# Other orders of interleaving in a fused cross-attention block: the strings that merge six stages of work

## The edit

All of the strings of `ORDERS` but no other line are replaced by others. Each letter still occurs as often in all, but the shared letters are spread differently over the iterations (the first string has 20 M instead of 24) and all are merged differently within them. The operations, their tiles and their waits are the same. The diff, cut to the first three iterations and the last:

```diff
--- before.py
+++ after.py
@@ -68,56 +68,56 @@
 
 
 ORDERS = (
-    "sssppspsssssMMspssMMpMMMspMMMsMMMMMMQTMMppMMMMMsM",
-    "MMMMMssMpsMMsQTSSMSMSMSSMopMSpSVSSVSMSMSMSpMMSSVMMSSusMSSOVSMMSSMVSSQToVMMSSsMMSSpSMMVMSSMpSMMVS"
-    "MMpMMSSMOSMQsSTSVMSMSSMMVSSMMsMSSMsMMpusMMSSVMSMVMoMQsSSuTOsSSMMVSMMSSMsSMSMVMMSSMSMSMSSMMVMMuSS"
-    "QVTSOSMSMoSM",
-    "msSMVSMMVMSMSMSMSMSMSMSMSMSMVQSppTSVOMupSSMVMSSMMSpMmSSMMmpMSSMVMMpMSSMVMMSSpQsOssTVSmMMSSMSuMSp"
-    "MSMSMmSVSSosMMVmSSMMuSmMSSMMmMMQSSVTomSSsOMsMVMSxSMMVMM",
-    "SScuMSMSMSSMMVMSMSssMSMSQVTSSMSMSMSMSooMVMMSScOMSMcVMSScuMMSmccSSMVMSSccMMocSSpQVcSSOTVpSMScMScM"
-    "ScSpVSSMMcccSpSMSMVmMSMpMSSMMpMMmcVMMcQpTVcOSmMSMcpSSMMcSMMScSmVMMSScMSSMmVcuMSSMocMoSmMScMSMVSQ"
-    "cTVMMOcSSMMcumSSMMcmSMMSV",
...
-    "cillooccgccccccfcccmcmlclcccckcllcmccmmlmccclmlmllccmllcclxlcllldgiglggkgggeggggglgkfllkkggkgggg"
-    "lggkjgglggkgggkgdkkkikjlkkkjjjjkkjkkjjekjjjjjjlkjjjjjkkjjkfjjjkj",
+    "sssppsssspMMspsMMsMpMMssMsMMMMMMMMQpTsMMsMMpp",
+    "MMsMMsMMsMMsMMMSMQSSTppSSuMMSSVpSSMMVSMSMSMSMSpSMSVMMSSsSSMMVOSMSMSMSVQTSSVMMSSsMMSSpMMVMSSMpuMM"
+    "VSSMMpMMSSOMSMQsSSTVMMSSMSMVMMsSMMsMMSSsMoMSSVMSSMVMuSSMQsSTsOMMSSVMSMSoMSsSMMVMSMSMSMSp",
+    "MSSMMVMMQoSSVTOSSMMSopSMSMuVSMMVMMSSMSMsoSMSMSMSMmSMSMVSQTpSVOMSSMpVMSSMMSpMMSmSMpMSSmMVSMMspSMS"
+    "MVMMSQupTOVSmMpMSSMSMuSMSMsSMSVSSmMMmVSSMMSSMSMumMSsssSMMVQSTmMMVMSMSOMSSMMssVMSSMMSSMSMSMSMVMMS"
+    "SQmsVxTSSM",
+    "MVMMSSMScMSMoSccSMMOScoSuuVMSSMccSMVMSSMccSpMSoMcSQVcSSTVpOScSMMSccSMSpmVSSMMcSopSMSccMVSmmMMpMS"
+    "MScMpMMVMcMQppTOcSVmMSMcSMSMcuSMSMcSMSMcVmSMMScSmMSMVcMSMSmMScMQSVTSVcoMMOSScSSMMcmMMcSSMMVMSSMV"
+    "SMMSSMSMum",
+    "SlMSMQdcxiSeVTVMpMSSMMMSMSMlSfMSMSMccOSSMMlucVcSSMMlloocSSocVSMMScQcVSTluScScSMMSlpSScOVcMMSlSSV"
...
+    "ccoofcclkmcccccccmccllclccclccccmcmlmlcccmlmlmmllccgllxccllkcdllggilgeglgglgglggfggkgggllkggggkg"
+    "gkkggglgkgggkgkkljjdikkkkkjejkjjkjkjjjjkjjkjfjkkjjjjjjkjkjjljkj",
 )
```

More of the change, by code:

```diff
@@ new lines @@
+    "MScMpMMVMcMQppTOcSVmMSMcSMSMcuSMSMcSMSMcVmSMMScSmMSMVcMSMSmMScMQSVTSVcoMMOSScSSMMcmMMcSSMMVMSSMV"
+    "SMMSSMSMum",
+    "SlMSMQdcxiSeVTVMpMSSMMMSMSMlSfMSMSMccOSSMMlucVcSSMMlloocSSocVSMMScQcVSTluScScSMMSlpSScOVcMMSlSSV"
+    "McpMSSlSSMVpcSSMMlpMMmSlcMcVSMcmlcSSMmpMMcQlpTcMMpSlOScVSMuMlMMSScVcVcmSMMSlSSmMMlSmSMMlSMMSmcSS"
+    "MMVVQcOTlMMmMlcumSMMloSScMlSMSMclMMSdSVSoMMSxlSMSMVMMQilSSl",
+    "TVcSMMOVMMSSMSMSMlSMSMSMScocMMlSSlVccSMMllSMcfSMceSVVQScuTSclcSSMMScSulSVcmSMcpMOpSlccScSVpSMMSl"
@@ new lines @@
+    "pSSoMMVuclMMcSplMMcSVclpMMmScMMQlSTcpSSMMplSSMMOcVSMlSSMmMcoVVcMMlSSmMMlMMlSmMMcSmllSMmQSSclTVMM"
+    "SSmSSMMcVMMScOlMMSSmcMuSSMVlMMSSlMSMVMMxdQlSSTiVSl",
+    "cMSMSMSMcSSOMMVMSMSeMulcSSMMVSllMocScMSMllcSSVScMSMcSQcSfVTlSSccMSMSlcSSVpMcOMpSlSSMoVcpmMmomSSl"
+    "cMSSVSpcSMMlMMSuplMVVcSMMlcpMOMQuloSScTpSSMMclMMuScVScSMMlMMSScVcSMMlcSmMpMSSlSmcSMMmlMoMSQmlTcO"
+    "VVMMSlmMMSScMMlSSMclSMMmcdlSSMMVMSlSMSMVxSMMQlTiSSVlSfOe",
+    "MMVcMMSSMSMSMSlMSMSlpccMoSSMVMlSccMMSSlSluuVcSMMcSSQmcVTcSlSMcMcSSlSSVOpccMMSlSSpccVMMSSlSScMpMV"
@@ new lines @@
+    "VcMMSSlMMcSmplSVScMMlSMomMOpQlcSTpSSMMlSSMMcVSScMMlpMMSScVcMSlMMuclSSmmMMcSSlMmScoMlMolVVQTmSSlM"
+    "MmMMcuOSMMclMMSScmMMlSSVMSSMdVMSMlSSMMQxllTSi",
+    "VcSMMVMSMMSlMlSMSMSeMcOSScfMMuloVSMccSSMlSSlMVccSSMMcSSQcVmTSlccSSMMSlVSppccOSMMSlSSVcccMMSSmpul"
+    "MSSVcpSMMlMucpScMMlMMVScSlMMQplTSSplMMSScVoOmMSSMpclSSMoMcVVcMlSSmmSSuMMlSSMMlmcMSMlMcmlSMMVVQTc"
+    "SSlMMmMMcomSSOMMclSMMcMSSMxVMMldSlSMSMVMMQlSSlTiVSe",
+    "MMcSSMSMlSMSfcMSuMVMSOcSMMSlluVSMMSccSMSMllScMMSoSVVccQSScTlSScMScSMlSVccSMMOpSplccpSSMVSMSlpScM"
@@ new lines @@
+    "MVcmulMMScSpcSMMlcSVMMSlMMmmpQlSSppTlooSMMcVcOSSMMlSSMMcVcVMMlMMcSSMlmMMSSlSSmMMmlMQcSSmcTVSlMMm"
+    "MMSSlMcVMMOSSmclMMcMSSMxVludMeMSlSMSVSSMMQlTSSl",
+    "ciVMSMlSuccMSMoSVSMSMSMSMSMflOScSMMoVlSMcSMScMllSMMccSVVQScSTlScScMSMSlSSppVOMMccSlSSVccpMMSSmlp"
+    "MScMVcSSMlMpMclMVcuMSSlMMcSpSMQcSTlpmMSMlOuopSScMMVlmMMSScVucVMMlScmScMMlSSmMMmlMMSmSMcSMlQTmllS"
+    "MMVVSSMMcSoSMMclSSMMOmlcMSSMVMSdxMlSMSMVSMMSQoilTSSlVS",
+    "MfMVMMOSSceMSMSMSMoSMccSlSMMVSlMlcSSMcuSMllSMmcVMcSQVcSScTSlcScSMuSMlVSpccSMMOpSloSSMpVMSSlcccSM"
@@ new lines @@
+    "MpVlMMplSSmVcMMlSSMMpcSMSMQlTSmcpScMlMScVSMMOSclSSMMcVVcSSmMMclMcMlMSmSlMupmSMlMSmMScMQlVVTmoMMS"
+    "ScuMSMlSSOcMMlMSSMcMMVmlSMMSlSMSMVMdMSxSQlTSSieVSMMVOMMSSMl",
+    "llcSMMMcSMSMcVMSSlccMMSSllMSSVcSSfMMVcuQcTcSSlMMoccSSlSSOVcucMMSlcMMSSSolMMSSVcclMMSScVSScMmmMlM"
+    "MSScSlMMVSSmcQlSSTcVSScOmMMoSSmlMMSmcuVVcSMMSmcMlSSMMmcSMSmlMMoluSMMlMSMSQlTVVSlcMlSSMMcSMMclSMM"
+    "cMlOSSMMVMMSSlMSxdMVMMQll",
+    "TScViMlSMcSSMMoVMSMSMSMOcSSMeMVMSMSllcMcSMSllSSMMQccfoSVuSSVTlSSccMSMSlVSccMMSSlucSMOcMSSlccSVSM"
@@ new lines @@
+    "MlMMSSVccSmSMcmMlMcVSMlMuMSSSclSScVmOSSmQTmolMMSScVVSmMMcMSSmMMcSSMlmmSMMcVSMMlMMlxMMSQlScTlloSc"
+    "MMSSlMcVMMcSlMOMSSlcMMSSVuMSSMlMSSMMoVMMdQll",
+    "cSTSccVSiMOMVeMolSlMSMfSMMSMSMSMcSSMMlmVSMMcclclSSMMucQVcSSoVTSSlccSMMSlVSOccuMMSSlSScMMcSlSVMcS"
+    "MlSSMMcVSScmMMlMmSSMcSlVMuMSSclSScOVSQSmmTSSlcVSSMMlSSMMcVmcMlSSMMmScSMlMMlMMucmMMllMMcQOVVTlSSM"
+    "mMcMSMSclMMcSSMMdVolSMMSSMSMlSSMMVSxMoMQlTSSil",
+    "VSMMVMMSSMMSMOeSMSMcclSSMMlclSVcMMSclMMSfMlQoccSSVVuuTSScclSMSScSMclmSVScOcMMSlSScccMMSulmSMSVMl"
@@ new lines @@
+    "SSMmMcVSScMMlSScMMVlMMSSSclScVocSSmQTmOSSlMMcVcVmMMSSmMlMMSSmoSScMMlmMMlMMlMlMSScMlQOVVxTclSSMMc"
+    "SSMMclMMScSdMeMlSVSMMSSMSuMlMSSMVMMiQll",
+    "TSSccVMMSSMSMSMfSooMSclOMlSMlVMSMVMSMuSccMSSMcllSScMMVcSQcSVTlSSccSMMSlmSOcVcMMSSomlcSVSSMMlMSSM"
+    "VccclcSSMMclSSVcMSSlSScVmSSmMMmOSSlSmcVMMSSlMSScQVVcTmlSmSSclSSmllcllcSSlcSlcxVOSScoSSdlVSSlSSVS"
+    "SeliSSlVOV",
+    "ccoofcclkmcccccccmccllclccclccccmcmlmlcccmlmlmmllccgllxccllkcdllggilgeglgglgglggfggkgggllkggggkg"
+    "gkkggglgkgggkgkkljjdikkkkkjejkjjkjkjjjjkjjkjfjkkjjjjjjkjkjjljkj",
```

## The computation

```python
x = attention(ln(x), ln(x), Wq1, Wkv1, Wo1, bo1) + x      # 16 heads of 16, 1024 keys, scale 64**-0.5
x = attention(ln(x), context, Wq2, Wkv2, Wo2, bo2) + x    # 154 keys
x = geglu_ff(ln(x), Wff1, bff1, Wff2, bff2) + x           # 256 -> 2 x 1024 -> 256
# then one head of 256 over the same context:
x = softmax((x @ Wq.T + bq) @ (ctx @ Wk.T + bk).T) @ (ctx @ Wv.T + bv) + x
```

## The kernel as it stood

| | |
|---|---|
| time, median of 3 | 1597.35 us (1594.31 to 1599.98) |
| profiled execution, time | 1594.31 us |
| its span | 1592.5 us |
| granted TensorE clock, mean | 0.988 |
| TensorE busy (matmuls) | 1517.4 us, 95% |
| TensorE weight loads | 991.7 us, 62% |
| VectorE | 1100.5 us, 69% |
| ScalarE | 942.4 us, 59% |
| GpSimd | 251.9 us, 16% |

### Profiler output for the unedited kernel

The page is one execution under the profiler, slowest core; times in us unless marked ns, Lnnn a source line. Parts: engine busy times, 40 slices in busy tenths (PEclk is TensorE's granted clock), DMA queues, the critical chain, the costliest instruction groups (busy, mean ns, idle before and its releaser), DMA issues.

```text
span 1592.5 us, 33034 instructions
## 1 busy us (share of the span) xinstructions
PE 1517.4 (95%) x12449; PEld 991.7 (62%) x12449; DVE 1100.5 (69%) x2269; ACT 942.4 (59%) x1928; POOL 251.9 (16%) x347
## 2 busy tenths in 40 slices
PE   6899999999999999999999999999999999998887
PEld 5554545575767657575766757566665657575666
DVE  4567786858677686867768696777778686853443
ACT  4265776656667565665657565665656556674343
POOL 2210322021212011121202111101011010012110
PEclk9899999999999999999999999999999999998999
DMA  8903342546131332646231141355322141313210
GB/s 233 223 15 111 113 90 82 102 102 128 58 78 39 79 73 60 119 98 117 52 87 57 60 97 56 82 100 103 64 63 58 45 76 37 76 35 85 58 35 14
DMA packets 178899, 129.81 MB, mean 82 GB/s; under 512 B 42867, under 2 KB 170677, under 8 KB 178485
## 3 DMA queue, kind: packets, MB, share of 16 engines
q1 hardware_dynamic: 178677, 127.69, 33.9%
q10 hardware_dynamic: 64, 0.02, 0.0%
HBM read 79.31 MB, written 47.74 MB: 80 GB/s over the span
## 4 chain that ended last, share of the span: by engine, by line
PE 79%; DVE 8%; DMA 5%; ACT 3%; issue 2%; SPq 2%; POOL 0%; DVEq 0%; POOLq 0%; ACTq 0%
PE ps_o L1762 13%; PE ps_max L1732 13%; PE ps_s L1750 12%; PE ps_last L1675 10%; PE ps_last L1684 7%; PE ps_pre L1520 4%; DVE mxh L1394 4%; PE ps_pre L1528 3%; PE ps_cross L1619 2%; PE ps_cross L1616 2%; PE ps_last L1528 2%; PE ps_cross L1643 1%; DMA den<-o_s 1%; ACT probs L1177 1%; PE ps_last L1712 1%
## 5 line engine op out<-in xcount | busy, mean ns | idle before, releaser
L1394 DVE TENSOR_REDUCE mxh<-ps_max 128x1 f32<-128x512 f32 x1024 | 655.1, 683 | 155.7 <-PE ps_max L1732 153.8
L1177 ACT ACTIVATE probs<-ps_s 128x512 f32<-128x512 f32 x1024 | 573.3, 599 | 281.0 <-PE ps_s L1750 241.8
L1732 PE MATMUL ps_max<-kst,qst 96*128 96x512 bf16 x1024 | 345.9, 384 | 19.3 <-DVE mxh L1394 7.3
L1750 PE MATMUL ps_s<-qst,kst 98*128 98x256 bf16 x2048 | 350.2, 274 | 6.2 <-ACT probs L1177 3.5
L1762 PE MATMUL ps_o<-probs,vg 128*17 128x256 f32 x4096 | 265.0, 382 | 0.0
L1750 PEld LDWEIGHTS ps_s<-qst,kst 98*128 98x128 bf16 x2048 | 174.3, 97 | 141.2 <-ACT probs L1177 53.9
L1732 PEld LDWEIGHTS ps_max<-kst,qst 96*128 96x128 bf16 x1024 | 93.2, 97 | 138.2 <-DVE mxh L1394 85.8
L1762 PEld LDWEIGHTS ps_o<-probs,vg 128*17 128x17 f32 x4096 | 100.2, 97 | 109.6 <-issue 35.1
L1352 DVE SCALAR_TENSOR_TENSOR th<-th,gb 128x256 f32<-128x256 f32 x128 | 58.9, 460 | 153.1 <-ACT gb L1152 153.0
L1675 PE MATMUL ps_last<-y_hi,wff_hi 128*128 128x256 f32 x448 | 140.4, 313 | 4.3 <-DVE hT L1355 2.2
L1675 PE MATMUL ps_last<-y_lo,wff_hi 128*128 128x256 f32 x448 | 126.4, 282 | 0.0
(11 more groups left out here) (270 smaller groups left out, 1954.0 us busy)
## 6 DMA issues: line engine op xcount, KB each, us to landing
parts_s<-qk_parts SPq DMA_DIRECT2D x28, 384.0 KB, 3.9
o_s<-o_sb SPq DMA_DIRECT2D x64, 128.0 KB, 2.1
o_s<-o_sb SPq DMA_DIRECT2D x32, 256.0 KB, 2.2
oT<-o_s SPq DMA_DIRECT2D x62, 128.0 KB
den<-o_s SPq DMA_DIRECT2D x62, 128.0 KB
q_s<-qk_parts SPq DMA_DIRECT2D x16, 384.0 KB, 2.4
q2st<-q_s SPq DMA_DIRECT2D x16, 384.0 KB, 5.1
q2st<-q_s SPq DMA_DIRECT2D x48, 128.0 KB, 5.9
```

What stands on the lines that cost most here:

```text
L1177: nc.scalar.activation(probs[:, step % PR, 2 * pair:2 * pair + 2, :].rearrange("p j q -> p (j q)"), ps_s[pair][:, :], ACT.Exp, scale=SCALE ...
L1394: nc.vector.tensor_reduce(mxh[:, i % PAIRS, i // PAIRS:i // PAIRS + 1], ps_max[i % 2][:, :], AX_X, ALU.max).then_inc(g_mx, 1)
L1732: mm(ps_max[i % 2][:, :], qst[0:ROWS, h, q * P:(q + 1) * P], kst[0:ROWS, h, half * 512:(half + 1) * 512], start=True, stop=True).then_inc( ...
L1750: last = mm(ps_s[pair][:, j * CH:(j + 1) * CH], kst[:, h, kt * P:(kt + 1) * P], qst[:, h, :], start=True, stop=True)
```

## Expected

The prediction took TensorE's matmuls (1517.4 us) as fixed, with only its 75.1 us of idle time movable; 0.7 + 3 + 1 = 4.7 us off 1597.35 gave 1592.7 us, 8 times in 10 between 1576 and 1608.

## Measured

Change in run time: +1.6%.

The new strings take 1622.96 us (median of four runs, 1615.53 to 1627.97) against 1597.71 us for the kernel before (with a fourth run, so 0.4 us above the median given ahead): 1.0156 times the kernel before, 95% interval 1.0113 to 1.0200. The profiled execution took 1619.92 us, its span 1618.1 us, at a mean granted clock of 0.980 against 0.988.

The account below looks back on a forecast made before the run.

Parts of the forecast that it names:

- every row of work stays and only TensorE's idle time can move: Whole kernel: the matmuls' 1517.4 us must be issued either way; only TensorE's 75.1 us of idle time can move much.
- the middle (400 to 1400 us): TensorE idle 21.3 us in 1,000 us; a better spread of M and S could take back perhaps 3 us.
- scattered and single: TensorE's waits besides 7.3 us for max tiles and 3.5 us for exponentials: scattered over single waits of one to three us.
- the 4.7 us that I had summed up: Whole kernel: gain of 0.7 us at the start, 3 in the middle and 1 in the tail, off 1597.35 us.
- The start: First 80 us, 20.0 us idle: one fewer M ahead of the first S, bound by VectorE, worth 0.7 us.
- the tail: Last 152 us, 24.8 us idle, little attention left to hide behind: nearly the same kind of merge, given 1 us.
- a small load that, I said, can't move: In the first 80 us: one 9.5 us wait for a load that comes before the first string.
- The strongest way to the other side: Cross-stack load closer to first use: one more us exposed in each of 12 chunks, nothing won, 1609 us; slower: chance 0.29.
- The 7.0 us for den at 378 us: Wait on the chain, cited with 8.2 us for k2st at 556 us as showing that such load waits exist already.

## Afterwards

### Why the prediction was wrong: a round trip through DRAM, with about 2 us less to cover it in each chunk

The main cause: in the new order TensorE reaches the first matmul of stage "last", the output projection, before the normalised sums are there. Between "cross" and "last" the sums and their denominators go through DRAM and back: SyncE stores the sums and loads the denominators, VectorE takes the reciprocal, and SyncE stores the inverses and loads inverses and sums. TensorE stood idle before that matmul for 18.4 us in all against 6.7 us, and matmuls behind such gaps ran at the lower clock level. With the wait for the inverse denominators taken out (the sums multiplied by themselves, so the output is not the reference's) and the load of the sums issued ahead of that of the inverses, the new order took 1586.2 us, 0.9917 of the kernel before, instead of 1623.0 us, 1.0156. The old order without the wait took 1591.7 us, 0.9958. So the round trip costs 37 us in the new order and 7 us in the old, and the 30 us between them are more than the whole difference of 25 us.

Why the new order exposes it: two small things add up, as read from the traces. It leaves TensorE 1.0 us less work between the end of "cross" and that matmul (19.6 us against 20.6 us where hardly anything waits, mean of 12 chunks), and the step from the reciprocal to the load of the inverses takes 1.0 us longer (5.9 against 4.9). Of these 2 us a chunk, 1.1 show as idle time right before the matmul (1.5 against 0.4). The old order had hardly any slack for it: with three steps of "last" about 1.4 us earlier (an estimate: five steps of the order, of which 74 take 20.8 us) it took 1644.9 us instead of 1599.4.

An example of the queue in the kernel after, SyncE's issues between "cross" and "last" of chunk 3, from the timeline (start us, us, engine and line). L745 belongs to the load of the cross stacks, L825 stores a shift, L685 the inverses, L812 a result, L694 loads the inverses and L689 the sums:

```profile
562.78 3.41 SPq L745 DMA_DIRECT2D v2b<-v_s  x4
566.23 0.68 SPq L825 DMA_DIRECT2D qst<-sh_hi  x1
566.95 0.65 SPq L825 DMA_DIRECT2D qst<-sh_lo  x1
567.65 0.58 SPq L685 DMA_DIRECT2D o_s<-den_c  x1
568.27 0.59 SPq L812 DMA_DIRECT2D out_dram<-xb  x1
571.88 1.37 SPq L694 DMA_DIRECT2D den<-o_s  x2
573.35 1.20 SPq L689 DMA_DIRECT2D oT<-o_s  x2
```

The reciprocal had been done at 561.9 us; its store waited 5.7 us behind the issues of others, and the load of the sums went out last. Only the second is new: before, this store waited 5.3 us too, but the load of the sums went out 3.8 us ahead of that of the inverses, not 1.5 us behind it. On average over chunks 0 to 11 the store waits 1.6 us after its reciprocal, against 0.8 before. With only such an order given to SyncE (the store of the inverses behind the stores of a shift in nine chunks, the load of the sums last in three) and all else as in the old kernel, the time was 1615.7 us, 1.0105 of before. The Trainium skill, "DMA: Bandwidth & Descriptors", section "Anatomy of one DMA — SWDGE (gpsimd) path", says, of transfers issued by GpSimd, that a wait on a semaphore happens on the issuing sequencer, ahead of dispatch, and not on the DMA engines. The rows of SyncE agree: L689 is issued right behind L694, which had to wait until 571.88 us for the inverses stored at 567.65.

Point by point:

- That every row of work stays and only TensorE's idle time can move was the first wrong step. The same matmuls took 1527.3 us instead of 1517.4, with the lower clock level in force for 44.4 us instead of 3.4 from 90 to 1420 us (67.6 instead of 40.5 us of the whole span). Idle time costs twice: 15.7 us as such, 9.9 us in the clock.
- That the middle (400 to 1400 us) would give back 3 of its 21.3 us of idle time was the step that decided the sign. It rose to 39.4 us. I read the small idle time as a reserve for gain; it was a sign that several waits were just covered. I also called all waits but those for max tiles and for the exponentials (3.5 us) scattered and single. The wait before the projection of "last" was there already, 6.7 us in six times, almost as much as the 7.3 us for max tiles.
- With the wait taken out of both, the new order is 5.4 us below the old. That is near the 4.7 us that I had summed up, but by luck. In those two runs the middle has 21.8 and 21.1 us of idle time, so the 3 us never came. The start (15.7 against 19.1 us) and the tail (22.9 against 25.2 us) have less. And the intervals only touch (0.9900 to 0.9933 and 0.9932 to 0.9985), while the new order had the load of the sums moved as well.
- The start: forecast 0.7 us better, measured 4.3 us less idle time in the first 80 us. Of these, 1.2 us lie in the wait for a small load that, I said, can't move (8.3 for 9.5 us). The tail: forecast 1 us, measured 1.1 us.
- The strongest way to the other side was one more us exposed in each of 12 chunks. It had the right kind of cause and about the right size of idle time (11.7 us more before the projection), but the wrong transfer. I named the load of the cross stacks, whose wait rose only from 1.9 to 5.7 us and stayed at 5.6 us in the run without any loss. The 7.0 us for den at 378 us, quoted beside it, were part of the round trip that mattered. It lacked the clock too (9.9 us), and its 1609 us was 14 us short.
- The range, 1576 to 1608 us, missed for the same two reasons: no term for the round trip, none for the clock.

What stays open: how the loss divides between the lesser work and SyncE's order. In the old order the queue alone costs 17 us. Two attempts to put it right in the new order (the store of the inverses ahead of the shift's stores, the load of the sums earlier) gave 1619.4 and 1623.7 us, no gain clear of noise. But in both the load of the inverses went out no sooner after the reciprocal (6.9 and 6.3 us for 5.9), so they settle nothing. Nor did the new order gain from three later steps of "last" (1621.6 us): the wait before the projection fell to 1.9 us, and waits for VectorE's max reductions rose from 10.0 to 16.6 us. Why they rose so far was argued from VectorE's order and not tested.

### What to carry to other kernels

In a kernel whose engines walk one merged order, look for each round trip through DRAM that ends ahead of an in-order engine, and compare its length (here about 20 us) with the work placed beside it; where the two are equal within a us or two, any reordering is a risk whatever it does for the rest. The steps placed beside the trip can be counted before a run (here 74.6 before and 70.1 after, by the letters of the strings), though their number alone did not rank the orders. Count the transfer queue as an engine with an order of its own: a store whose data is ready goes out only after the issues ahead of it, 0.65 us for one and over 5 us for a batch. Price new waits on TensorE at more than their idle time, since matmuls behind some of them run slower (here 9.9 us beside 15.7).

### What the runs showed of the hardware

In a densely used TensorE, gaps of less than 2 us went with stretches at the 1.2 GHz level. With the new order a gap of 1.8 us ending at 293.1 us was one, and the eight matmuls behind it took 3.66 us instead of 1.9. I had not expected gaps so short to cost clock. But not each one did: a gap of 1.8 us ending at 673.5 us had none, nor had one of 2.4 us ending at 1285.2 us with the old order. The stretches behind the first two (kernel after, TensorE's granted clock is the number ahead of the DMA share):

```profile
293.00:297.00 4.00, 3.92 (x13) 3.07 (x14) 2.53 (x6) 0.00 (x0) 0.00 (x0) 0.57 0.06 21
...
673.00:677.00 4.00, 3.50 (x29) 2.29 (x29) 3.97 (x8) 1.09 (x2) 0.00 (x0) 1.00 0.33 88
```
